# The value product of a 1,024-pixel attention in three passes of split operands, with the turned exponentials kept in two places of 256 pixels

### Which function is being tuned?

```python
# first layer
perceived = depthwise_conv3x3(x, w_perc) + b_perc      # 128 -> 384 channels
hid = gelu(perceived @ w_up1.T + b_up1)                # 384 -> 256
h   = x + hid @ w_up2.T + b_up2                        # 256 -> 128
h   = h + local_attention_3x3(h, w_qkv, b_qkv)         # 3x3 windows
# second layer
xn  = group_norm(h, gamma, beta, groups=8, eps=1e-3)
q, k, v = xn @ Wq + bq, xn @ Wk + bk, xn @ Wv + bv     # each 1024 x 128 per image
attn = softmax(q @ k.T * 128 ** -0.5)                  # 1024 x 1024 per image
out  = xn + (attn @ v) @ Wp + bp
```

### Which lines change?

`vv_t` and each turned tile are split. ScalarE copies the turned tile `et_f` into `et_hi` (fp32r) and GpSimd writes `et_lo`, the difference; the same is done for `vv_t` with `vv_hi` and `vv_lo`. `values` makes 24 fp32r products in place of 8 fp32 ones: eight pairs with `et_hi`, then eight with `et_lo`. `et_f`, `et_lo` and `et_hi` have two places of 256 pixels each, used in turn, in place of one `et` of 1,024 pixels; so `et_turn` waits for the value product two calls earlier of the same image, where it had waited for that of the image before. The calls of every engine are put in a new sequence, the plan of the banks follows it, and a load of x moves by three moves. The core of the diff (the new sequence is shown for GpSimd's turn alone):

```diff
-        et = placed("et", [128, TILES, PIX], et_at)
+        vv_hi = placed("vv_hi", [128, TILES, 128], vv_at + 4 * TILES * 128, F32R)
+        vv_lo = sb("vv_lo", [128, TILES, 128], F32R)
+        et_f, et_lo, et_hi = ([placed(f"{name}_{k}", [128, TILES, 256], et_at + 4 * TILES * (2 * k + half) * 256, dt) for k in range(2)]
+                              for name, half, dt in (("et_f", 0, F32), ("et_lo", 0, F32R), ("et_hi", 1, F32R)))
...
+        def turned(x, t):
+            return x[(t // 2) % 2][:, :, (t % 2) * 128:(t % 2 + 1) * 128]
...
             def values(n, j):
-                pixels_ = slice(j * 256, (j + 1) * 256)
-                te.wait_ge(*et_ready.after(n, 2 * j + 1))
-                te.wait_ge(*vv_ready.after(n, 1))
+                out_ = bank("pv", j, n)[:, 0:256]
+                te.wait_ge(*et_hi_ready.after(n, 2 * j + 1))
+                te.wait_ge(*vv_lo_ready.after(n, 1))
                 te.wait_ge(*bank_free("pv", j, n))
                 for kt in range(TILES):
-                    mm = te.matmul(bank("pv", j, n)[:, 0:256], vv_t[:, kt, :], et[:, kt, pixels_],
-                                   start=kt == 0, stop=kt == TILES - 1)
+                    te.matmul(out_, vv_lo[:, kt, :], et_hi[j % 2][:, kt, :], start=kt == 0, stop=False)
+                    te.matmul(out_, vv_hi[:, kt, :], et_hi[j % 2][:, kt, :], start=False, stop=False)
+                te.wait_ge(*et_lo_ready.after(n, 2 * j + 1))
+                for kt in range(TILES):
+                    mm = te.matmul(out_, vv_hi[:, kt, :], et_lo[j % 2][:, kt, :], start=False, stop=kt == TILES - 1)
                 mm.then_inc(pe["pv"].handle, 1)
...
+            def vv_hi_half(n, k):
+                act.wait_ge(*vv_ready.after(n, k))
+                act.wait_ge(*pe["pv"].after(n - 1, 3))
+                act.activation(vv_hi[:, 4 * k:4 * k + 4, :], vv_t[:, 4 * k:4 * k + 4, :], ACT.Copy).then_inc(vv_hi_ready.handle, 1)
+
+            def et_hi_part(n, t):
+                act.wait_ge(*et_ready.after(n, t))
+                act.activation(turned(et_hi, t), turned(et_f, t), ACT.Copy).then_inc(et_hi_ready.handle, 1)
...
+            def vv_lo_half(n, k):
+                four = slice(4 * k, 4 * k + 4)
+                pool.wait_ge(*vv_hi_ready.after(n, k))
+                minus(vv_lo[:, four, :], vv_t[:, four, :], vv_hi[:, four, :].bitcast(F32)).then_inc(vv_lo_ready.handle, 1)
+
+            def et_lo_part(n, t):
+                pool.wait_ge(*et_hi_ready.after(n, t))
+                minus(turned(et_lo, t), turned(et_f, t), turned(et_hi, t).bitcast(F32)).then_inc(et_lo_ready.handle, 1)
...
             def turn_program(it):
                 a, b, c, d = it, it + 1, it + 2, it + 3
+                et_lo_part(a, 0)
+                residual(a, 0)
+                et_lo_part(a, 1)
+                et_lo_part(a, 2)
                 g_lo_part(c, 0)
                 g_lo_part(c, 1)
+                et_lo_part(a, 3)
                 inverse_deviation(b)
+                et_lo_part(a, 4)
                 xn_lo_half(b, 0)
+                et_lo_part(a, 5)
+                g_lo_part(c, 2)
                 h_lo_half(c, 0)
-                g_lo_part(c, 2)
-                residual(a, 0)
+                g_lo_part(c, 3)
                 xn_lo_half(b, 1)
-                g_lo_part(c, 3)
+                et_lo_part(a, 6)
+                et_lo_part(a, 7)
                 h_lo_half(c, 1)
                 residual(a, 1)
                 differences(d)
                 transform(d)
                 t_lo_part(d, 0)
                 t_lo_part(d, 1)
+                vv_lo_half(b, 0)
                 t_lo_part(d, 2)
+                vv_lo_half(b, 1)
...
-                dve.wait_ge(*pe["pv"].after(n - 1, t // 2))
-                dve.transpose(et[:, :, t * 128:(t + 1) * 128].rearrange("p b (q j) -> p q b j", q=4),
+                dve.wait_ge(*pe["pv"].after(n, t // 2 - 2))
+                dve.transpose(turned(et_f, t).rearrange("p b (q j) -> p q b j", q=4),
                               e_by_keys[t % 2][:, :].rearrange("p (q b j) -> p q b j", q=4, b=TILES)) \
                    .then_inc(et_ready.handle, 1)
```

More of the change, by code:

```diff
@@ L721, in fill_program @@
                 k(1, 1)
+                scores(0, 0)
+                v(1, 0)
+                local_scores(1, 0)
                 q(1, 1)
-                local_scores(1, 0)
-                scores(0, 0)
+                scores(0, 1)
                 local_scores(1, 1)
+                scores(0, 2)
+                v(1, 1)
                 local_scores(1, 2)
-                scores(0, 1)
-                v(1, 1)
-                scores(0, 2)
+                local_scores(1, 3)
                 local_probs_t(1, 0)
@@ L749, in fill_program @@
                 group_moments(1)
+                scores(0, 6)
+                values(0, 1)
+                up2(2, 0)
                 scores(0, 7)
-                up2(2, 0)
-                values(0, 1)
+                v(2, 0)
+                qq(1, 0)
+                vv(1, 0)
                 kk(1, 0)
-                v(2, 0)
+                up2(2, 1)
+                v(2, 1)
+                kk(1, 1)
                 output_projection(0, 0)
-                qq(1, 0)
+                k(2, 0)
                 q(2, 0)
-                up2(2, 1)
+                values(0, 2)
+                scores(1, 0)
                 qq(1, 1)
[L760 to L763, removed]
+                q(2, 1)
                 values(0, 3)
-                scores(1, 0)
-                vv(1, 0)
+                output_projection(0, 1)
+                k(2, 1)
                 vv(1, 1)
-                k(2, 1)
-                output_projection(0, 1)
-                q(2, 1)
             def turn_program(it):
@@ L774, in turn_program @@
                 scores(a, 1)
+                scores(a, 2)
                 local_scores(b, 0)
                 local_scores(b, 1)
-                scores(a, 2)
+                local_scores(b, 2)
                 conv(c, 0)
+                conv(c, 1)
                 scores(a, 3)
-                local_scores(b, 2)
-                conv(c, 1)
+                local_scores(b, 3)
+                local_probs_t(b, 0)
+                scores(a, 4)
                 conv(c, 2)
-                local_probs_t(b, 0)
@@ L797, in turn_program @@
                 group_moments(b)
                 up2(c, 0)
+                values(a, 1)
                 scores(a, 7)
-                values(a, 1)
+                output_projection(a, 0)
                 v(c, 0)
+                qq(b, 0)
+                kk(b, 0)
+                values(a, 2)
+                vv(b, 0)
+                q(c, 0)
                 k(c, 0)
-                kk(b, 0)
-                qq(b, 0)
-                output_projection(a, 0)
-                values(a, 2)
+                up2(c, 1)
@@ L821, in drain_program @@
                 scores(B - 3, 1)
+                scores(B - 3, 2)
+                local_scores(B - 2, 1)
+                local_scores(B - 2, 2)
                 conv(B - 1, 0)
-                local_scores(B - 2, 0)
-                local_scores(B - 2, 1)
-                scores(B - 3, 2)
+                scores(B - 3, 3)
+                local_probs_t(B - 2, 0)
                 conv(B - 1, 1)
-                local_probs_t(B - 2, 0)
+                local_scores(B - 2, 3)
+                scores(B - 3, 4)
@@ L1042, in et_copy @@
                 act.wait_ge(*et_ready.after(n, t - 1))
-                act.activation(et[:, :, t * 128:(t + 1) * 128].rearrange("p b (q j) -> p b q j", q=4),
+                if t % 2 == 0:
+                    act.wait_ge(*pe["pv"].after(n, t // 2 - 2))
+                act.activation(turned(et_f, t).rearrange("p b (q j) -> p b q j", q=4),
                                score_tile(n, t)[:, :].rearrange("p (b j q) -> p b q j", b=TILES, q=4), ACT.Copy) \
@@ L1125, in fill_program @@
                 t_hi_part(1, 1)
+                take(1, 0, 1)
                 gelu(0, 2)
-                take(1, 0, 1)
+                gelu(0, 3)
                 g_hi_part(0, 2)
-                gelu(0, 3)
                 g_hi_part(0, 3)
@@ L1133, in fill_program @@
                 h_hi_half(0, 1)
+                k_half(0, 0)
+                t_hi_part(1, 2)
+                scale_biases()
                 q_half(0, 0)
-                t_hi_part(1, 2)
-                k_half(0, 0)
                 k_half(0, 1)
@@ L1179, in fill_program @@
                 pt_pair(1, 0)
+                t_hi_part(2, 1)
+                take(2, 0, 1)
+                exp(0, 2)
                 local_scale(1, 1)
-                t_hi_part(2, 1)
-                exp(0, 2)
-                take(2, 0, 1)
+                et_hi_part(0, 0)
+                vv_hi_half(0, 0)
+                exp(0, 3)
                 local_exp(1, 3)
+                local_scale(1, 2)
+                pt_pair(1, 1)
+                t_hi_part(2, 2)
                 take(2, 2, 3)
-                local_scale(1, 2)
```

(356 more changed lines are left out.)

343 lines of the change are left out of this document (157 added, 186 removed), and 54 rows, old and new, of tables (BANK_PLAN, DRAIN_PLAN, FILL_PLAN).

### Where does the old version spend its time?

How to read it: one execution, slowest core, us unless ns; L and a number is a source line. 1 busy time by engine, 2 the same in 40 slices (tenths; PEclk the granted TensorE clock), 3 DMA queues, 4 the chain that set the end, 5 groups by cost and what they waited for, 6 DMA issues and landing times.

```text
span 970.6 us, 18839 instructions
## 1 busy us (share of the span) xinstructions
PE 944.2 (97%) x5572; PEld 843.2 (87%) x5572; DVE 780.5 (80%) x1594; ACT 614.4 (63%) x1252; POOL 354.7 (37%) x334
## 2 busy tenths in 40 slices
PE   4989999999999999999999999999999999999997
PEld 4977989889898998989899898988989899898886
DVE  6766987888787888978789797887978788787973
ACT  2477657656575676657666575776657667567653
POOL 4626161441605335161442615244161533513111
PEclk9999999999999999999999999999999999999999
DMA  5101748446385754838557284844838575444674
GB/s 100 23 2 25 117 67 120 89 81 101 59 108 97 100 84 81 107 61 119 97 82 102 62 107 80 117 83 80 101 60 110 97 98 85 79 74 84 134 140 77
DMA packets 158210, 84.67 MB, mean 87 GB/s; under 512 B 75616, under 2 KB 158048, under 8 KB 158176
## 3 DMA queue, kind: packets, MB, share of 16 engines
q1 hardware_dynamic: 157328, 83.86, 55.0%
q10 hardware_dynamic: 848, 0.39, 0.2%
HBM read 9.76 MB, written 8.39 MB: 19 GB/s over the span
## 4 chain that ended last, share of the span: by engine, by line
PE 89%; issue 4%; POOL 2%; ACT 2%; DVE 2%; DMA 1%; SPq 1%; DVEq 0%; ACTq 0%; POOLq 0%
PE work L649 22%; PE work L482 11%; PE work L484 11%; PE work L483 11%; PE work L555 4%; PE work L577 4%; PE ps_s L482 3%; PE work L618 3%; PE ps_t L482 3%; PE ps_s L484 3%; PE ps_s L483 3%; PE ps_t L484 3%; PE ps_t L483 3%; PE work L541 3%; PE work L608 1%
## 5 line engine op out<-in xcount | busy, mean ns | idle before, releaser
L649 PE MATMUL work<-et,vv_t 128*128 128x256 f32 x1024 | 232.6, 380 | 0.0
L649 PEld LDWEIGHTS work<-et,vv_t 128*128 128x128 f32 x1024 | 191.2, 190 | 25.0
L1384 POOL TENSOR_TENSOR g_lo<-u,g_hi 128x512 fp32r<-128x512 f32 x60 | 76.3, 1284 | 309.2 <-ACT g_hi L948 309.2
L482 PE MATMUL work<-t_lo,wc_hi 128*128 128x256 f32 x576 | 168.7, 293 | 5.2 <-DVE wc_lo L1632 5.2
L1816 DVE STREAM_TRANSPOSE et<-e_by_keys 128x1024 f32<-128x1024 f32 x126 | 155.5, 1235 | 10.6 <-DMA e_by_keys<-e 9.5
L484 PE MATMUL work<-t_hi,wc_hi 128*128 128x256 f32 x576 | 163.4, 284 | 0.0
L483 PE MATMUL work<-t_hi,wc_lo 128*128 128x256 f32 x576 | 162.3, 282 | 0.0
L482 PEld LDWEIGHTS work<-t_lo,wc_hi 128*128 128x128 f32 x576 | 110.0, 191 | 6.4 <-issue 5.6
L1051 ACT ACTIVATE a_all<-work 128x256 f32<-128x256 f32 x64 | 40.6, 638 | 111.7 <-PE work L649 111.7
L483 PEld LDWEIGHTS work<-t_hi,wc_lo 128*128 128x128 f32 x576 | 110.5, 192 | 0.7
L484 PEld LDWEIGHTS work<-t_hi,wc_hi 128*128 128x128 f32 x576 | 109.5, 190 | 0.0
(11 more groups left out here) (185 smaller groups left out, 2251.5 us busy)
## 6 DMA issues: line engine op xcount, KB each, us to landing
e_by_keys<-e SPq DMA_DIRECT2D x504, 128.0 KB, 3.6
x_in<-in_x SPq DMA_DIRECT2D x64, 128.0 KB, 4.3
out<-r_tok SPq DMA_DIRECT2D x32, 256.0 KB, 3.1
w_up_t<-in_L_conv_w_up SPq DMA_DIRECT2D x1, 384.0 KB, 3.8
const<-in_const ACTq DMA_DIRECT2D x1, 166.0 KB, 4.7
y<-in_L_conv_w_up ACTq DMA_DIRECT2D x1, 128.0 KB, 4.6
y<-in_L_conv_w_qkv SPq DMA_DIRECT2D x1, 128.0 KB, 4.7
const<-in_const ACTq DMA_DIRECT2D x1, 64.0 KB, 4.3
```

The source lines that it names most:

```text
L482: te.matmul(dst, wh, xl, start=first, stop=False)
L649: mm = te.matmul(bank("pv", j, n)[:, 0:256], vv_t[:, kt, :], et[:, kt, pixels_], start=kt == 0, stop=kt == TILES - 1)
L1384: return pool.tensor_tensor(dst, full, hi, ALU.subtract)
```

### What were the times without the change?

| what | us |
|---|---|
| median of three runs (lowest to highest) | 970.99 (970.47 to 972.08) |
| the profiled execution's own time | 972.48 |
| its span in the profile | 970.6 |
| TensorE busy | 944.2 (97%) |
| VectorE busy | 780.5 (80%) |
| ScalarE busy | 614.4 (63%) |
| GpSimd busy | 354.7 (37%) |
| share of TensorE in the chain that ended last | 89% |
| share of line L649 (`values`) in that chain | 22% |

### Did it help?

The kernel now needs 1.0% less time.

The changed kernel takes 963.38 us (median of 20 runs, 956.00 to 971.24) against 972.08 us before (20 runs, 970.47 to 973.88): ratio 0.990, 95% interval 0.9877 to 0.9923. It is faster, by about 9 us where 31 were forecast. The ratio leaves out its two longest runs, 970.85 and 971.24 us, which count as slow; the other 18 scatter over 12 us (956.00 to 968.40), where the kernel before scatters over 3.

A forecast was written before the change was run, and what follows sets the result against it. TensorE was taken to bound the steady state. Of 40 us won on value calls 37 remain after the tail, giving 934 us; 6 us of waits make 940 us, range 929 to 960.

The forecast's parts named there:

- TensorE bounds the kernel, so a shorter value product shortens it: Steady state: TensorE is busy all 58 us of an image's turn, so shortening its stream shortens the kernel unless it starves.
- A value call goes from 3.45 to 2.82 us, 40 us in all: TensorE's value calls of 256 pixels: 24 split products replace 8 fp32 ones, 0.63 us less for each of 64 calls.
- The splitting of the operands goes to ScalarE and GpSimd, which have room: Copies bring ScalarE to 47.6 us an image, subtractions GpSimd to 45, all under a turn of about 55.5 us.
- 6 us of waits, from the loop through three engines and two places: TensorE waits 6 us over the run: turned tiles pass three engines, and two places await the product two calls earlier.
- The new sequence changes nothing by itself: New order of the engines' calls: the forecast gave it no term of its own.
- a gain for all but the last few calls: Tail: the last image's turned tiles come late, so the last few value calls gain nothing; 37 us of 40 remain.
- The way to a slower kernel: GpSimd's subtractions come late by 1 us a call: Value calls: late subtractions stall TensorE, 64 us of waiting outweigh 40 won, about 995 us; chance of slower 0.12.

### Why was the prediction wrong?

Three medians measured on one chip, beside the kernel before at 971.51 us, split the outcome. With the new sequence, the two places and the old fp32 product the kernel took 980.41 us: +8.9. With the product in three passes and GpSimd's run of instructions cut short it took 950.16 us: -30.3. As changed, with the run uncut, it took 964.87 us: +14.7. The sum is -6.6 us on that chip (about -9 in the comparison of 20 runs), where -31 were forecast.

The main cause of the lost gain, 14.7 us of it, is that a run of GpSimd instructions holds off a VectorE operation. In some turns VectorE's two-operand operation of the input transform, 0.43 us at its shortest, takes 5.6 us, and the turn 58.65 us and not 55.68. One profile of the changed kernel had three such executions and a span of 956.5 us, another five and 964.6 us; with GpSimd's run cut short, or with the operation moved one call earlier, the profile had none and a span of 948.1 us. A single wait that stops GpSimd's run beside it brought the median from 964.87 to 950.16 us and the scatter from 8 us to 1.2. The second cause, 8.9 us, is the new sequence with its two places, nearly all of it at the run's two ends.

Point by point:

- *TensorE bounds the kernel, so a shorter value product shortens it.* Right. An undisturbed turn went from 57.66 to 55.68 us, with TensorE busy throughout.
- *A value call goes from 3.45 to 2.82 us, 40 us in all.* The mechanism was right, the size too large. A call without a change of operand kind beside it does take 2.82 us (464.64 to 467.46). But the turn became 2.0 us shorter, not 2.5: 0.50 us a call, and against the same sequence with the fp32 product 57.78 to 55.68, 0.53 a call. The forecast took one call of 3.45 us, and one rate of the convolution, for all. From a call's first product to the start of what follows it, the four calls of that turn took 3.53, 3.45, 3.26 and 3.32 us before (from 464.86, 471.40, 478.74 and 488.51 us), 3.39 in the mean, and 2.90, 2.82, 2.82 and 3.19 us after (from 458.73, 464.64, 472.05 and 480.45), 2.93 in the mean: 0.46 us a call and not 0.63. The first and the last of those after follow products of another operand kind, and the last pauses some 0.15 us for the low part.
- *The splitting of the operands goes to ScalarE and GpSimd, which have room.* This step failed. The sums were right: a turn of 55.7 us has GpSimd busy for 43.6 us (45 forecast) and ScalarE for 46.2 (47.6 forecast). What was missing is that two engines with room can still hold each other up. GpSimd's added work and the new sequence put that operation of VectorE's at the head of an unbroken run of GpSimd instructions of 5.4 us; in the same sequence without that work it never took more than 0.94 us. Busy shares don't show that; the trace of before did in small: the same operation took 0.94 us in nearly all turns there and 0.415 us at its shortest.
- *6 us of waits, from the loop through three engines and two places.* This term was too small, and the waits came from elsewhere. Over the whole run TensorE waited 1.1 us for low parts, short pauses not counted, and VectorE 4.9 us for a free place. The holding off cost 14.7 us, and the forecast had no term for it.
- *The new sequence changes nothing by itself.* The forecast gave it no term. With the fp32 product it cost 8.9 us, nearly all before the third image's group moments (+7.8 us in the profile) and behind the last one's (+2.8); these two are of an execution some 3 us longer than the others, with TensorE at half clock from 69.5 to 86.5 us, so a part of them belongs to that execution. In the changed kernel these two are +2.5 and +1.1 us: fill and tail gave nothing, where the forecast counted a gain for all but the last few calls. Which calls of the fill cost the time, and whether the order or the two places did, was not tried and stays open.
- *The way to a slower kernel: GpSimd's subtractions come late by 1 us a call.* It did not happen; but for pauses of some 0.15 us the low parts were late twice, by 0.9 us at most.

The Trainium skill, page "SBUF — State Buffer", section "SBUF: two separate sides", says that a VectorE instruction with two SBUF inputs and a GpSimd instruction that reads SBUF contend for an exclusive lock, and that the one that starts first holds it for its whole instruction while the other is blocked. The ordinary turns agree: 1.49 us, until the one GpSimd instruction ends. The late ones go further: the operation waited past the ends of five GpSimd instructions and got in only at the end of the sixth, when GpSimd paused, so here the measurement decides. The runs show when the operation got in; that the two contend for a lock is taken from the page.

### What carries over to other kernels?

When work is given to GpSimd because it has room, look up which two-operand VectorE operations will stand beside it, and compare their shortest and longest durations in the trace: a median of 1.5 us where the minimum is 0.43 was the sign here. Keep GpSimd's runs short there, if need be by a wait that it hardly feels. And when a kernel's scatter grows with a change, here from 3 to 12 us, count the late turns in two profiles before redoing the sums: here a race between engines was behind it.

### What did the runs show of the hardware that was not expected?

- A VectorE operation was held off by GpSimd over several instructions in a row: 5.6 us for an operation of 0.43 us at its shortest, through a run of six. With the run cut to two it was 2.8 us. Whether it got in after the first instruction or only at the end of the run differed between turns of one run with starts alike to 0.1 us.
- While VectorE was held off, GpSimd ran at its plain pace: an `r_tok` of 1.32 us and four `d` in 2.89 us, against 1.50 and 3.05 us in the turn where VectorE got in.
- In two of the five late turns of one profile the granted clock fell to half, 1.2 GHz, within 1.4 us of the end of a TensorE wait of 1.8 us; those turns took 59.3 and 59.8 us and the other three, with waits as long and the clock at its full 2.4 GHz, 58.6 us.
